# A three-layer edge convolution with residual layernorm: the node table and the run masks moved in other pieces, the predicated copies' masks taken from PSUM, and the next-rows step put first in VectorE's step

**Trace summary.** One profiled execution on the slowest core, in us unless ns is written; L12 is line 12 of the kernel. 1 busy time (PEld: TensorE's weight loads), 2 busy tenths in 40 slices (PEclk: granted clock), 3 DMA queues, 4 the chain that ended last, 5 costly groups with the idle time before them and its releaser, 6 DMA issues.

```text
span 2183.7 us, 37524 instructions
## 1 busy us (share of the span) xinstructions
PE 1449.2 (66%) x6587; PEld 741.8 (34%) x6587; DVE 1270.0 (58%) x3215; ACT 1268.9 (58%) x2816; POOL 1588.1 (73%) x1662
## 2 busy tenths in 40 slices
PE   6850787666667676588888888778888898800000
PEld 2320344333333333244444444434444444400000
DVE  8980465323333333366666666556666666668787
ACT  7950454434444444355555555456666666668888
POOL 7774777757777777577777777577777777657776
PEclk9985899878998889799999999999999999955555
DMA  7766899642222222244434444345555555545555
GB/s 169 169 169 228 204 231 215 135 97 56 54 53 53 56 53 53 52 78 80 80 79 79 79 79 79 66 87 106 106 104 107 104 107 105 98 125 154 154 155 137
DMA packets 511015, 239.91 MB, mean 110 GB/s; under 512 B 377611, under 2 KB 479504, under 8 KB 509832
## 3 DMA queue, kind: packets, MB, share of 16 engines
q0 software_dynamic: 52704, 64.96, 17.7%
q1 hardware_dynamic: 318560, 88.40, 17.5%
q10 hardware_dynamic: 139720, 86.22, 14.8%
HBM read 142.62 MB, written 95.54 MB: 109 GB/s over the span
## 4 chain that ended last, share of the span: by engine, by line
POOL 48%; issue 26%; DMA 19%; DVE 3%; PE 2%; SPq 1%; ACT 1%; POOLq 0%; DVEq 0%; ACTq 0%
POOL rows L579 41%; DMA rows<-edge_rows,idx 8%; POOL paired_rows L602 5%; DMA idx<-start_of 2%; POOL rows L626 2%; DMA xi_rows<-rows 2%; DMA rows<-x_in,idx 2%; DMA pair_idx<-dst_word 2%; DMA idx<-dst_row 1%; DVE arena L1151 1%; PE feat_ps L704 1%; DMA rows<-node_table,idx 1%; PE value_ps L730 1%; DVE arena L1171 1%; DMA idx<-src_i 1%
## 5 line engine op out<-in xcount | busy, mean ns | idle before, releaser
L579 POOL DMA_INDIRECT rows<-edge_rows,idx x784 | 740.5, 944 | 268.8 <-issue 227.3
L762 PE MATMUL hidden_ps<-arena,w_sb 128*128 128x512 f32 x1176 | 613.4, 646 | 12.7 <-DVE arena L1074 4.5
L579 POOL DMA_INDIRECT rows<-node_table,idx x392 | 390.4, 996 | 119.5 <-issue 117.0
L852 ACT ACTIVATE arena<-value_ps,b_sb 64x256 f32<-64x256 f32 x588 | 276.1, 470 | 333.9 <-PE value_ps L730 317.4
L704 PE MATMUL feat_ps<-ident,rows 128*128 128x128 f32 x1176 | 198.2, 293 | 399.8 <-DMA rows<-node_table,idx 219.9
L868 ACT ACTIVATE arena<-hidden_ps,b_sb 128x512 f32<-128x512 f32 x588 | 394.8, 686 | 84.8 <-PE hidden_ps L762 68.3
L844 ACT ACTIVATE arena<-feat_ps 64x512 f32<-64x512 f32 (+1 forms) x294 | 174.3, 593 | 408.2 <-PE feat_ps L704 379.3
L730 PE MATMUL value_ps<-arena,w_sb 128*64 128x256 f32 x2352 | 350.6, 423 | 0.4 <-ACT arena L868 0.4
L704 PEld LDWEIGHTS feat_ps<-ident,rows 128*128 128x128 f32 x1176 | 129.9, 146 | 636.3 <-issue 360.0
L1074 DVE TENSOR_TENSOR_SCAN arena<-arena,feat_ps 64x512 f32<-64x512 f32 (+1 forms) x196 | 250.5, 1278 | 155.6 <-PE feat_ps L704 152.4
L1102 DVE TENSOR_TENSOR_SCAN arena<-mask_ps,arena 65x512 f32<-65x512 f32 x196 | 250.4, 1278 | 140.8 <-ACT arena L852 140.2
(11 more groups left out here) (111 smaller groups left out, 1190.8 us busy)
## 6 DMA issues: line engine op xcount, KB each, us to landing
edge_rows<-made_all ACTq DMA_DIRECT2D x392, 128.0 KB
rows<-edge_rows SPq DMA_DIRECT2D x196, 128.0 KB
rows<-edge_rows,idx POOLq DMA_INDIRECT x980
node_table<-arena ACTq DMA_DIRECT2D x7, 1848.0 KB, 18.5
arena<-x_in ACTq DMA_DIRECT2D x7, 1792.0 KB, 11.8
early<-x_in SPq DMA_DIRECT2D x28, 448.0 KB, 5.2
next_rows<-early SPq DMA_DIRECT2D x28, 448.0 KB, 3.8
rows<-x_in SPq DMA_DIRECT2D x98, 128.0 KB
```

Of the source, the lines that this page charges most:

```text
L579: pool.indirect_dma_start(out=places[:, t, :], out_offset=None, in_=table, in_offset=bass.IndirectOffsetOnAxis(ap=idx[k][:, t:t + 1], axis ...
L762: pe.matmul(hidden_ps[:, h, :], w1_sb[:, l, h * P:(h + 1) * P], feat[b][:, :], start=True, stop=True).then_inc(hidden_made, 1)
L852: last = act.activation(value[b][0:D, e * G // 2:(e + 1) * G // 2], value_ps[e * D:(e + 1) * D, :], ACT.Identity, bias=b2_sb[e * D:(e + 1) ...
```

**Timings so far.**

| | before |
|---|---|
| median of 3 runs | 2186.29 us (2181.28 to 2188.4) |
| the profiled execution: its time, its span | 2185.53 us, 2183.7 us |
| busy: PE, PE weight loads, VectorE (DVE), ScalarE (ACT), GpSimd (POOL) | 1449.2, 741.8, 1270.0, 1268.9, 1588.1 us |
| chain that ended last | POOL 48%, issue 26%, DMA 19% |
| first gather of node_table (layer 0 begins) | 215.8 us |
| last gather of node_table | 895.9 us |
| node_table stores: issued, from issue to landing (min, median, max) | 152.1 to 159.4 us; 6.3, 18.5, 28.1 us |
| same_run loads: count, size, median to landing | 4, 1568 KB each, 23.6 us |
| ahead_skip loads: count, size, median to landing | 28, 7 KB each, 3.6 us |

**Computes.**

```python
def _edge_conv(x, src, dst, w1, bb1, w2, bb2):
    xi = x[dst]
    xj = x[src]
    m = jnp.concatenate([xi, xj - xi], axis=-1)          # 50000 x 128
    h = jax.nn.relu(m @ w1 + bb1) @ w2 + bb2             # 128 -> 256 -> 64
    agg = jax.ops.segment_sum(h, dst, num_segments=N)
    cnt = jax.ops.segment_sum(jnp.ones((dst.shape[0],), h.dtype), dst, num_segments=N)
    return agg / jnp.maximum(cnt, 1.0)[:, None]

y = x
for l in range(3):
    y = _edge_conv(y, src, dst, W1[l], b1[l], W2[l], b2[l])
    if l < 2:
        y = jax.nn.relu(y)
out = _layernorm(x + y)
```

**Modification.**

- node_table is filled and stored in 7 pieces again, but piece a now holds, in each partition, 8 runs of 7 rows that lie 49 rows apart, where it held 56 rows side by side: a run is 7 x 264 = 1848 bytes, where the piece was 14784 bytes. The filling takes two ScalarE copies a piece, one a word, and the first of them waits for all pieces of x.
- same_run is loaded with two transfers of 64 x 512 bytes in each of the 98 steps of layer 0, where four transfers of 64 x 25088 bytes were issued in step 35.
- The masks of the predicated copies (ahead_skip, 8 bytes a piece; pair_same) are no longer loaded by DMA: VectorE copies them into the free one of the two feat_ps banks, and the predicated copies read them there.
- The step that makes next_rows stands first in VectorE's step, not last, and TensorE waits for the chunk before ahead of its transposes in the first 29 steps.

```diff
--- before.py
+++ after.py
@@ -63,6 +63,7 @@
 PER = R // P
 PIECES = 7
 PIECE = PER // PIECES
+RUN = 7
 EARLY = 36
 SEGS = 7
 SEG = PER // SEGS
@@ -147,6 +148,10 @@
         arena = sb("arena", [P, PER * W])
         arena_at = [0]
 
+        def piece_of(rows_of):
+
+            return rows_of.rearrange("p (c a r) w -> p a c r w", a=PIECES, r=RUN)
+
         def carve(words, partitions=P):
             at = arena_at[0]
             arena_at[0] += words
@@ -169,7 +174,6 @@
         lo = early[:, 3 * NG * T:4 * NG * T]
         oh_hi = early[:, 4 * NG * T:5 * NG * T].bitcast(BF16).rearrange("p (a t g) -> p a t g", a=2, t=OH // 2)
         ahead = early[:, :].rearrange("p (k s r d) -> p k s r d", k=SLOTS, s=SEGS, d=D)
-        ahead_skip = [sb(f"ahead_skip{k}", [P, SEGS, NEXT], I32) for k in range(SLOTS)]
         after_rows = sb("after_rows", [P, SEGS, D])
         dst_word = sb("dst_word", [P, NG * T], I32)
 
@@ -204,7 +208,6 @@
         pair_row = sb("pair_row", [P, NG * 2], I32)
         idx = [sb(f"idx{k}", [P, T], I32) for k in range(SLOTS)]
         pair_idx = [sb(f"pair_idx{k}", [P, T], I32) for k in range(SLOTS)]
-        pair_same = [sb(f"pair_same{k}", [P, T], I32) for k in range(SLOTS)]
 
         rows = [sb(f"rows{k}", [P, T, PITCH]) for k in range(SLOTS)]
         flat = [r[:, :, :].rearrange("p t w -> p (t w)") for r in rows]
@@ -232,6 +235,8 @@
         count_ps = hidden_ps[0:NG, 0, :]
         signs_ps = hidden_ps[0:NG, 1, :]
         prefix_ps = value_ps[0:NG, 0:1]
+        same_ps = [bank[:, 0:T // 2].bitcast(I32) for bank in feat_ps]
+        skip_ps = [bank[:, 0:SEGS * NEXT].bitcast(I32).rearrange("p (s r) -> p s r", s=SEGS) for bank in feat_ps]
         facts_ps = [bank.rearrange("p (t h) -> p t h", t=T)[:, :, 0:NG] for bank in
                     (feat_ps[0][:, :], feat_ps[1][:, :])]
         first_ps = mask_ps[0][0:1, 0:P]
@@ -271,7 +276,7 @@
         after_turned = sem("after_turned")
         after_made = sem("after_made")
         after_in = sem("after_in")
-        ahead_skip_loaded = sems("ahead_skip_loaded", SLOTS)
+        skip_shown = sem("skip_shown")
         next_found = sem("next_found")
         ahead_loaded = sems("ahead_loaded", SLOTS)
         ahead_step = sem("ahead_step")
@@ -280,7 +285,7 @@
         same_prev_made = sem("same_prev_made")
         paired = sems("paired", SLOTS)
         pair_idx_loaded = sems("pair_idx_loaded", SLOTS)
-        pair_same_loaded = sems("pair_same_loaded", SLOTS)
+        same_shown = sem("same_shown")
         copied = sem("copied")
         chosen = sem("chosen")
         facts_made = sem("facts_made")
@@ -455,7 +460,6 @@
             def load_ahead(c, k):
 
                 at = bass.ds(SEG - (c + 1) * NEXT, NEXT)
-                sp.dma_start(ahead_skip[k][:, :, :], skipped[:, :].rearrange("p (s r) -> p s r", s=SEGS)[:, :, at])                    .then_inc(ahead_skip_loaded[k], 16)
                 sp.dma_start(ahead[:, k, :, :, :], by_part(x).rearrange("p (s r) d -> p s r d", s=SEGS)[:, :, at, :])                    .then_inc(ahead_loaded[k], 16)
 
             def store_ahead(c, k):
@@ -504,7 +508,6 @@
                     load_index(i, k)
                     if late:
                         sp.dma_start(pair_idx[k][:, :], dst_word[:, cols(n)]).then_inc(pair_idx_loaded[k], 16)
-                        sp.dma_start(pair_same[k][:, :], same_prev[:, cols(n)]).then_inc(pair_same_loaded[k], 16)
                     else:
                         load_near(i, k)
                     if l == 0 and late is False:
@@ -698,6 +701,8 @@
                         else:
                             pe.wait_ge(near_loaded[k], 16 * (nears_before(l, k) + i + 1))
                         wait(pe, feat_copied, at + n - 1)
+                        if l == 0 and late is False and (not isinstance(n, int) or n <= NEXT_CHUNKS):
+                            wait_alone(pe, ahead_made, n)
                         if l:
                             wait(pe, feat_filled, at - NG + n - 1)
                         for t in range(T):
@@ -818,25 +823,23 @@
             act.wait_ge(place_in, 16)
             for a in range(PIECES):
                 act.wait_ge(x_in_arena[a], 16)
-                act.activation(node_rows[:, a * PIECE:(a + 1) * PIECE, D:W].bitcast(I32).rearrange("p j a -> p a j"),
-                               place_n[:, :, a * PIECE:(a + 1) * PIECE], ACT.Copy).then_inc(node_filled, 1)
+            for a in range(PIECES):
+                for b in range(2):
+                    last = act.activation(piece_of(node_rows)[:, a, :, :, D + b].bitcast(I32),
+                                          place_n[:, b, :].rearrange("p (c a r) -> p a c r", a=PIECES, r=RUN)[:, a, :, :], ACT.Copy)
+                last.then_inc(node_filled, 1)
                 act.wait_ge(node_filled, a + 1)
-                act.dma_start(by_part(node_table)[:, a * PIECE:(a + 1) * PIECE, :], node_rows[:, a * PIECE:(a + 1) * PIECE, :])\
+                act.dma_start(piece_of(by_part(node_table))[:, a, :, :, :].rearrange("p c r w -> p c (r w)"),
+                              piece_of(node_rows)[:, a, :, :, :].rearrange("p c r w -> p c (r w)"))\
                     .then_inc(node_stored, 16)
             act.wait_ge(node_stored, 16 * PIECES)
+            act.wait_ge(line_stored, 32)
 
             for l in range(L):
                 at = l * NG
 
                 def stages(i, k, late):
                     n = i * SLOTS + k
-                    if l == 0 and isinstance(n, int) and n == EARLY - 1:
-                        act.wait_ge(line_stored, 32)
-                        for c in range(2):
-                            for a in range(2):
-                                act.dma_start(same_run[xi_part(a), c * R // 2:(c + 1) * R // 2],
-                                              goes_on[a:a + 1, c * R // 2:(c + 1) * R // 2].broadcast_to([D, R // 2]))\
-                                    .then_inc(runs_in, 16)
                     if exists(n):
                         wait(act, hidden_made, 2 * (at + n - 1))
                         act.wait_ge(turned, at + n + 1)
@@ -871,6 +874,10 @@
                         s_next, use = (k + 1) % SLOTS, i + (k + 1) // SLOTS - early_uses()
                         act.wait_ge(paired[s_next], 16 * (T // 2) * (use + 1))
                         act.activation(near_half(0, s_next), paired_rows[s_next][:, :, :], ACT.Copy).then_inc(copied, 1)
+                    if l == 0 and exists(n):
+                        for a in range(2):
+                            act.dma_start(same_run[xi_part(a), bass.ds(n * G, G)],
+                                          goes_on[a:a + 1, bass.ds(n * G, G)].broadcast_to([D, G])).then_inc(runs_in, 16)
                     if has_step(l, g):
                         act.wait_ge(rows_made, at + g + 1)
                     if l < L - 1 and exists(g):
@@ -1040,25 +1047,33 @@
                     first = isinstance(n, int) and n == 0
                     if first:
                         dve.wait_ge(after_in, 16 * SEGS)
+                        dve.wait_ge(facts_made, 3)
                     else:
                         dve.wait_ge(ahead_made, n)
                     dve.wait_ge(ahead_loaded[k], 16 * (i + 1))
-                    wait_alone(dve, ahead_skip_loaded[k], 16 * (i + 1))
+                    wait_alone(dve, feat_copied, n)
+                    dve.tensor_copy(skip_ps[(k + 1) % 2], skipped[:, :].rearrange("p (s r) -> p s r", s=SEGS)
+                                    [:, :, bass.ds(SEG - (n + 1) * NEXT, NEXT)]).then_inc(skip_shown, 1)
+                    wait_alone(dve, skip_shown, n + 1)
                     later = after_rows[:, :, :] if first else ahead[:, (k - 1) % SLOTS, :, 0, :]
                     for r in range(NEXT - 1, -1, -1):
-                        dve.copy_predicated(ahead[:, k, :, r, :], ahead_skip[k][:, :, r:r + 1].broadcast_to([P, SEGS, D]), later)                            .then_inc(ahead_step if r else ahead_made, 1)
+                        dve.copy_predicated(ahead[:, k, :, r, :], skip_ps[(k + 1) % 2][:, :, r:r + 1].broadcast_to([P, SEGS, D]), later)                            .then_inc(ahead_step if r else ahead_made, 1)
                         if r:
                             wait_alone(dve, ahead_step, (NEXT - 1) * n + NEXT - r)
                         later = ahead[:, k, :, r, :]
 
                 def stages(i, k, late):
                     n = i * SLOTS + k
+                    if l == 0 and late is False and (not isinstance(n, int) or n < NEXT_CHUNKS):
+                        make_ahead(n, i, k)
                     if late and exists(n):
 
                         wait_alone(dve, copied, n - EARLY + 1)
-                        wait_alone(dve, pair_same_loaded[k], 16 * (i - early_uses() + 1))
+                        wait_alone(dve, feat_copied, n - 1)
+                        dve.tensor_copy(same_ps[k % 2], same_prev[:, bass.ds(n * T + 1, T // 2, 2)]).then_inc(same_shown, 1)
```

(8 more changed lines are left out.)

**Effect.** The kernel now needs 2.5% less time.

| | before | after |
|---|---|---|
| median (lowest to highest, runs) | 2184.97 us (2181.28 to 2188.4, 4) | 2130.33 us (2128.92 to 2133.28, 4) |
| ratio, 95% interval | | 0.9752 (0.9731 to 0.9773) |
| span of the profiled execution | 2183.7 us | 2127.2 us |

The kernel is 54.6 us faster. GpSimd's own instructions mark where the time went. All times in the next table are starts, read from the traces' groups of GpSimd's gathers; the last column is what each stretch gained.

The account below looks back on a forecast made before the run. GpSimd's gathers were taken to bound the kernel where the change acts, about 0.94 us each with 0.30 us behind. 18 + 16.5 + 6 = 40.5 us off 2186.3 gave about 2146 us, range 2128 to 2172.

Parts of the forecast that it names:

- back-pressure: Early steps of layer 0, DMA share 0.87: 136 gathers busy 148.74 us where 0.94 us each would be 128, some 20 us.
- Node table, 18 us: Before layer 0: small transfers pass between 1848-byte pieces, stores land near 190 us, GpSimd starts at about 197, not 215.8.
- same_run, 16.5 us: Late steps of layer 0: four loads hold GpSimd 16.9 us; spread over 98 steps they cost nothing, 16.5 us gained.
- Early steps, 6 us of 20: Early layer 0: mask loads leave, but ScalarE's two more issues a step and TensorE's wait leave 6 us of 20 gained.
- The risk that was named: Layer 0's 36 early steps: ScalarE's issues and TensorE's wait add 1.3 us each, 47 us in all, giving 2198 us.

**Why the forecast held within its range, and which of its terms was too small.**

**What was forecast.** 2146 us, with a range of 2128 to 2172: 18 us from the smaller node_table pieces, 16.5 from the spread same_run loads, and 6 of some 20 us of "back-pressure" in the early steps of layer 0. Measured were 2130.33 us, 54.6 less than before, near the low end of the range. The two profiles show where: GpSimd starts its gathers of node_table 17.8 us earlier, its first 144 of them take 20.4 us less, the rest 16.8 less, and the change to layer 1 takes 1.5 us less, the cause of which was not looked for.

**The main cause of the gain** is that GpSimd, whose gathers bound layer 0, no longer stands still or is held there. Three things of about equal size did that. With the node_table stores in big pieces again, all else new, the kernel took 2147.75 us (18.1 us given back). With the same_run loads in one burst again it took 2148.43 us (18.8 given back). With the masks of VectorE's predicated copies in SBUF and these copies straight behind a scan again (the next-rows step last, TensorE's wait gone, still no 8-byte mask loads) it took 2154.84 us (24.3 given back), and the gathers of the first 36 steps took 201.5 us; they took 200.2 in before and 179.8 in the changed kernel.

**Node table, 18 us: right in size, with one step off.** The store of xi_rows that GpSimd waited for took 27.21 us among pieces of 14784 bytes and 9.84 among pieces of 1848, and with big pieces alone put back 27.11. But the stores were to land at about 190 us as before. They landed at about 197, as ScalarE needed 5.6 us for an issue instead of 0.87; that hid behind GpSimd, which was through with its earlier gathers at 198.0. By these marks, another microsecond or two there would have cost time. That slower issuing also left only three pieces under way when the store of xi_rows was issued, against five in before and the last one right behind it, and no run tells whether this or the shorter runs of bytes freed the store. The Trainium skill, page "DMA: Bandwidth & Descriptors", section "Queues, rings and completion order", says that a DMA engine takes turns between the queues it has work for, a packet at a time. The 27.21 and 9.84 us are compatible with that; the order of the packets was not read from any trace.

**same_run, 16.5 us: right.** The burst held a small index load for 35.18 us and GpSimd for 16.9; spread, the index load takes 3.58 us. The two issues a step cost nothing that the early steps show (179.8 us for 144 gathers with them, 180.0 without).

**Early steps, 6 us of 20: this term was mis-sized, and its cause was wrong.** All of it came, 20.4 us. The forecast read gathers of over 0.94 us as pressure of the full DMA engines, and so expected ScalarE's new issues and TensorE's new wait to eat most of the gain. With all of the 20 the forecast's own sum would have been about 2132 us. The gathers were held by VectorE, not by DMA: after, the DMA engines were busy 0.91 of this stretch, against 0.87 in before, and no gather but one (1.01 us) was longer than 1.0 us. What held them is a predicated copy with both inputs in SBUF, queued straight behind a scan. All 27 long gathers of before start during the scan or the first copy and end 0.78 to 0.79 us after that copy's end. These runs show it:

- In the kernel before, with the masks read from PSUM and all the 8-byte loads left in place, no gather was long, and the kernel took 2170.51 us (13.4 less).
- In the kernel before, with masks in SBUF and only a small, useless VectorE copy of 128 x 4 words and a wait put between scan and predicated copy, the gathers' excess (their time over 0.944 us each) fell from 20.4 to 5.9 us and the kernel took 2168.42 us (16.7 less). Of the gathers that start between 0.2 us after a scan's start and the predicated copy, 19 of 20 were long before and 0 of 28 with the small copy.
- In the changed kernel with masks in SBUF, without the 8-byte loads, it took 2137.78 us with such a small copy in between (46.1 less than before) and 2154.84 us with it moved elsewhere (30.3 less); the excess was 3.8 and 22.1 us.

**The 8-byte loads** did not lengthen the gathers. Put back alone into the changed kernel they cost 13.0 us (2142.65 us), of which 8.1 lie in the early steps, where GpSimd then waits 12.4 us for index loads that SyncE, busy issuing 71.1 of 90 us, issues late. But in the kernel before with the small copy added they stood in place and GpSimd waited 2.1 us for index loads; the early steps took 185.0 us, over 179.8 by no more than the gathers' excess. So the end of the holding alone accounts for the 20.4 us; that the loads were gone as well kept the new kernel, in which TensorE waits for VectorE's chunk, from losing part of it again. That it is this wait which makes the loads dear is inferred from the kernels that have both, and no run took it out alone.

**The risk that was named** was that ScalarE's new issues and TensorE's new wait lengthen each of the 36 early steps by 1.3 us. They did not: without the issues these steps took 180.0 us instead of 179.8. With masks in SBUF, the kernel took 2139.85 us with TensorE's wait and the next-rows step first in VectorE's step, and 2137.78 with the wait gone and the step last; the ratios' intervals overlap, and the early steps took 184.1 and 183.7 us.

**What stays open.** Masks in SBUF with the step first gave back 10.2 us, and the early steps show only 4.3 of them; 3.1 more lie at the change to layer 1, where GpSimd waited 17.6 us for the last stores of layer 0 against 14.5, and the rest behind it was not followed up. That wait was 16.0 us in before and 15.9 to 17.8 in all eight other kernels, so 1.4 to 3.3 us of what each run made from the changed kernel gave back lie there, for a reason that is not known. The two kernels made from before also reached layer 0 some 3 us earlier than before did, which their edits do not explain; runs of the kernel before itself lie between 2179.52 and 2189.53 us. Why the hold begins with the scan is inferred from who stands behind whom in VectorE's queue; no record shows the port itself.

**What to carry to other kernels.**

Where GpSimd issues the gathers that bound a kernel, look at the duration of single gathers, not at their mean: a few of up to two and a half times the length, always beside the same VectorE instruction, point to a hold and not to DMA pressure. Take one of that instruction's inputs from PSUM. Where no bank is free, a short VectorE instruction with a wait between it and a long one ahead of it brought most of that here. And cut large background transfers to pieces and spread them where small index loads and stores share the DMA engines with them, but look at what the issuing engine then pays.

**What the runs showed of the hardware.**

- A VectorE predicated copy with two SBUF inputs (128x448, 0.65 us) queued directly behind a scan of 1.28 us delayed GpSimd's indirect gathers that started from some 0.2 to 0.3 us after the scan's start; a held gather ended 0.78 us after the copy's end and took up to 2.39 us instead of 0.94. With a small copy and a wait between the two, only gathers that started while a predicated copy ran were delayed, by up to 0.45 us. A gather that had started 0.66 us ahead of the copy ended after 0.95 us, with the copy running over its end. The Trainium skill, page "SBUF — State Buffer", section "🔬 SBUF: two separate sides", describes the port pair that VectorE and GpSimd share as an exclusive lock that whoever starts first holds for the whole instruction. That a gather waits for the whole copy agrees with these runs; that the hold began before the copy's recorded start is what they add. In the other order they show no hold: a copy that began 0.66 us into a gather took 0.66 us, as the others do.
- The late steps' predicated copy (128x128, 0.31 us, masks in SBUF in before, no scan straight ahead of it) lengthened only the few gathers that started in its first 0.14 us, to 0.97 to 1.03 us, ending 0.80 us after its end. Over 200 us that does not show: 161 gathers in 151.24 us, 0.94 each. With the masks in PSUM, gathers that started there took 0.94.
- A VectorE predicated copy of 128x448 with its mask in PSUM (0.66 us) delayed no gather: all 34 that started during one in after took 0.94 us.
- A DMA issue of ScalarE with 128 x 8 runs of 1848 bytes took 5.6 to 6.1 us from the fourth on (0.6 for the first two), one with 128 of 14784 bytes 0.87 us in the median.
- DMA engines busy at a share of 1.01 and 1.02 (269 and 264 GB/s, from 250 to 300 and 300 to 350 us of after) did not delay GpSimd's gathers: they took 37.8 us of each 50 us, as in quiet stretches.
